# Rows gathered onto their own nodes' lanes in 28 dealt-out tiles, in place of a compacted list of 16 tiles or more

## What was changed

The list is gone. A needed node's rows go to the lane that the node has in `adjT`: the row's number is computed by three DVE operations on a chunk of tiles, and a node that isn't needed gets a number out of bounds, so that nothing is fetched for its lane. There are 28 tiles, each of up to 128 rows, and six slots; a slot is free as soon as ACT and DVE have read it. The columns of `adjT` aren't fetched again. The host deals the nodes out over tiles and lanes. The last two tiles are multiplied by the weights directly, the others in pairs get their scale by one set of small operations, and ACT applies it.

```diff
-CHUNKS = [(0, 4), (4, 8), (8, 16), (16, 24), (24, 32)]
-K1 = 5
-SURE = 16
-RING = 3
-ACT_COLS = (2304, 704)
+CHUNKS = [(0, 2), (2, 4), (4, 8), (8, 12), (12, 16), (16, 20), (20, 24), (24, 28), (28, 32)]
+RING = 6
+BUFS = 4
+DIRECT = (OTHERS - 2, OTHERS - 1)
+GROUPS = [(2 * u, 2 * u + 2) for u in range(OTHERS // 2 - 1)] + [(DIRECT[0], DIRECT[0] + 1), (LAST, LAST + 1)]
+ACT_COLS = 2560
...
         def _(pool):
...
+            for t in range(OTHERS):
+                pool.wait_ge(fetch_ready, t + 1)
+                if t < RING:
+                    pool.wait_ge(slot_cleared[t], 1)
                 else:
-                    fetch_rows(d, P)
-
-            fetched_tiles(pool, fetch_tile)
+                    pool.wait_ge(dve_taken, t - RING + 1)
+                    pool.wait_ge(act_summed, t - RING + 1)
+                at = bass.IndirectOffsetOnAxis(ap=fetch[:, t:t + 1], axis=0)
+                if t < LAST:
+                    nc.gpsimd.indirect_dma_start(
+                        out=slots[:, t % RING, :], out_offset=None, in_=table[:, :], in_offset=at,
+                        bounds_check=LAST * P - 1, oob_is_err=False).then_inc(got[t % RING], 16)
...
         def _(act):
...
+            def scale_tiles(u):
+                act.wait_ge(c_ready, u + 1)
+                for t in range(*GROUPS[u]):
+                    if t >= BUFS:
+                        act.wait_ge(tile_added, t - BUFS + 1)
+                    nc.scalar.activation(g[:, t % BUFS, :], relu[:, t % BUFS, :], ACT.Copy,
+                                         scale=c[:, t:t + 1]).then_inc(g_ready, 1)
...
+            for u, (t0, t1) in enumerate(GROUPS):
+                for t in range(t0, t1):
+                    sum_tile(t)
+                    if t == t0 and 0 < u <= IN_ORDER_FROM:
+                        scale_tiles(u - 1)
+                take_roots(u)
+                if u >= IN_ORDER_FROM and t0 < DIRECT[0]:
+                    scale_tiles(u)
...
         def _(dve):
...
+            def find_needed(k):
+                t0, t1 = CHUNKS[k]
+                s = slice(t0, t1)
                 dve.wait_ge(adjT_in[k], 16)
+                step(nc.vector.tensor_reduce(most[:, s], adjT[:, s, :], AX_X, ALU.max, apply_absolute_value=True))
+                step(nc.vector.scalar_tensor_tensor(out=picked[:, s], in0=most[:, s], scalar=0.0, in1=code[:, s],
+                                                    op0=ALU.is_gt, op1=ALU.mult))
+                nc.vector.tensor_scalar(fetch[:, s], picked[:, s], float(NONE), None,
+                                        ALU.add).then_inc(fetch_ready, t1 - t0)
+
+            def sum_columns(t, a, b, at):
+                half = (b - a) // 2
+                left, right = columns(t, a, a + half), columns(t, a + half, b)
+                return mark(nc.vector.scalar_tensor_tensor(out=left, in0=left, scalar=0.0, in1=right, op0=ALU.add,
+                                                           op1=ALU.add, accum_out=sum_dve[:, at:at + 1]))
+
+            def take_tile(t):
+                dve.wait_ge(got[t % RING], arrived(t))
+                read = mark(nc.vector.bn_stats(stats[:, t, :], x_rows(t)))
+                if t < LAST:
+                    sum_columns(t, ACT_COLS, N, t)
+                dve.wait_ge(dve_step, read)
+                step(nc.vector.bn_aggr(meanvar[:, t, :], stats[:, t, :]))
+                if t >= BUFS and t - BUFS < DIRECT[0]:
+                    dve.wait_ge(g_ready, t - BUFS + 1)
+                ins = nc.vector.tensor_scalar(relu[:, t % BUFS, :], x_rows(t), meanvar[:, t, 0:1], 0.0, ALU.subtract,
+                                              ALU.max)
...
+            def take_degrees(u):
+                t0, t1 = GROUPS[u]
                 s = slice(t0, t1)
...
+                    dve.wait_ge(act_summed, t1)
+                    dve.wait_ge(dve_step, steps[0])
+                    step(nc.vector.scalar_tensor_tensor(out=degree[:, s], in0=sum_dve[:, s], scalar=1.0,
+                                                        in1=sum_act[:, s], op0=ALU.add, op1=ALU.add))
...
+                step(nc.vector.scalar_tensor_tensor(out=product[:, s], in0=degree[:, s], scalar=FLOOR,
+                                                    in1=spread[:, s], op0=ALU.max, op1=ALU.mult))
+                step(nc.vector.reciprocal(inverse[:, s], product[:, s]))
+                nc.vector.scalar_tensor_tensor(out=inverse[:, s], in0=degree[:, s], scalar=FLOOR, in1=inverse[:, s],
+                                               op0=ALU.is_gt, op1=ALU.mult).then_inc(inverse_ready, 1)
+                dve.wait_ge(rooted, u + 1)
...
+            for t in range(OTHERS):
+                take_tile(t)
+                if t == GROUPS[u][1] - 1:
+                    take_degrees(u)
+                    u += 1
+                if t % 2 == 1 and MASKS_FIRST + t // 2 < len(CHUNKS) - 1:
+                    find_needed(MASKS_FIRST + t // 2)
...
         def _(pe):
...
+            def add_tile(t):
+                pe.wait_ge(g_ready, t + 1)
+                last = t == DIRECT[0] - 1
+                ins = add_nodes(t // HALF, g[:, t % BUFS, :], adjT[:, t, :], t % HALF == 0, last)
+                if not last:
+                    ins.then_inc(tile_added, 1)
...
+            for t in range(DIRECT[0]):
+                if t < len(SUM_CHUNKS) - 1:
...
+                        pe.wait_ge(adjT_in[t + 1], 16)
+                    column_sums(t)
...
+            weigh_direct(0)
+            weigh_second()
+            add_direct(0)
+            weigh_direct(1)
+            add_direct(1)
...
+def engine_of(partition):
+    return 8 * (partition // 64) + (partition // 4) % 8
...
 def other_nodes(core):
-    return np.flatnonzero(owner() != core)
+
+    others = np.flatnonzero(owner() != core).reshape(2, P, HALF)
+    partition = np.argsort(engine_of(np.arange(P)), kind="stable").reshape(CORES * 2, P // 16).T.reshape(P)
+    placed = np.empty((2, HALF, P), others.dtype)
+    placed[:, :, partition] = others.transpose(0, 2, 1)
+    return placed.reshape(OTHERS * P)
```

More of the change, by code:

```diff
@@ L41 @@
 OTHERS = TILES - OWN_TILES
[L42 to L48, removed]
-CHUNKS = [(0, 4), (4, 8), (8, 16), (16, 24), (24, 32)]
-EARLY_CHUNKS = 2
-ACT_CHUNK = 3
-K1 = 5
-SURE = 16
[L54 to L64, removed]
-RING = 3
-ACT_COLS = (2304, 704)
-LAST_ACT_COLS = (1536, 704)
+HALF = OTHERS // 2
+ROW = C + N
+LAST = OTHERS - 1
+LAST_HEAD = 2816
+CHUNKS = [(0, 2), (2, 4), (4, 8), (8, 12), (12, 16), (16, 20), (20, 24), (24, 28), (28, 32)]
+MASKS_FIRST = 3
+RING = 6
+BUFS = 4
+DIRECT = (OTHERS - 2, OTHERS - 1)
+GROUPS = [(2 * u, 2 * u + 2) for u in range(OTHERS // 2 - 1)] + [(DIRECT[0], DIRECT[0] + 1), (LAST, LAST + 1)]
+IN_ORDER_FROM = 11
+ACT_COLS = 2560
+LAST_ACT_COLS = (1536, 512)
+SUM_CHUNKS = [(4 * c, 4 * c + 4) for c in range(TILES // 4)]
+LOOPS_AT = 7
+NORM_OWN_AT = 8
+COLSUM_DONE_AT = 8
+TURN_AT = 9
+OWN_DEGREES_AT = 11
+SCALE_OWN_AT = 13
+ADD_OWN_AT = 15
+CLOSE_FIRST_AT = 15
+WEIGH_FIRST_AT = 18
+POOL_BLOCKS = 2
 EPS = 1e-5
@@ L96, in build_program @@
         adjT = sb("adjT", [P, TILES, OWN])
-        slots = sb("slots", [P, RING + 1, ROW])
+        slots = sb("slots", [P, RING, ROW])
         xs = sb("xs", [P, OWN_TILES, C])
[L99 to L102, removed]
+        g_own = y_sb = sb("own_rows", [P, OWN_TILES, C])
+        relu = sb("relu", [P, BUFS, C])
+        g = sb("g", [P, BUFS, C])
+        relu_turned = sb("relu_turned", [P, 2, KC * P])
@@ L160, in build_program @@
         consts_in = sem("consts_in")
[L161 to L162 removed]
+        got = [sem(f"got{s}") for s in range(RING)]
+        got_rest = sem("got_rest")
         pool_step = sem("pool_step")
         consts_ready = sem("consts_ready")
[L165 to L169, removed]
[L170 to L173 removed]
+        slot_cleared = [sem(f"slot_cleared{s}") for s in range(RING)]
+        fetch_ready = sem("fetch_ready")
+        act_step = sem("act_step")
+        dve_step = sem("dve_step")
+        act_summed = sem("act_summed")
+        dve_taken = sem("dve_taken")
+        inverse_ready = sem("inverse_ready")
+        rooted = sem("rooted")
+        c_ready = sem("c_ready")
+        g_ready = sem("g_ready")
+        tile_added = sem("tile_added")
+        loops_added = sem("loops_added")
         colsum_made = sem("colsum_made")
@@ L196, in build_program @@
         dinv_row_ready = sem("dinv_row_ready")
-        z_copied = sem("z_copied")
+        z_made = [sem(f"z_made{half}") for half in range(2)]
         z_ready = [sem(f"z_ready{half}") for half in range(2)]
-        last_columns_ready = sem("last_columns_ready")
+        first_weighed = sem("first_weighed")
+        columns_scaled = sem("columns_scaled")
+        direct_relu = sem("direct_relu")
+        relu_turn_made = sem("relu_turn_made")
+        relu_turned_ready = sem("relu_turned_ready")
+        weighed = sem("weighed")
+        direct_ready = sem("direct_ready")
         y_made = sem("y_made")
```

(182 more changed lines are left out.)

528 lines of the change are left out of this document (177 added, 351 removed).

## What the kernel has to compute

```python
h = jnp.maximum(_layernorm(x, axis=-1), 0.0)
A = adj + jnp.eye(N)                      # N = 4096
deg = A.sum(axis=1)
dinv = jnp.where(deg > 0, jax.lax.rsqrt(deg), 0.0)
A = A * dinv[:, None] * dinv[None, :]
R, D = h[:2048] @ weightr, h[2048:] @ weightd
out = A @ jnp.concatenate([R, D]) + bias
return x + leaky_relu(out, negative_slope=0.01)
```

## Baseline

| what | before |
|---|---|
| time, median of 3 runs (lowest to highest) | 177.74 us (176.75 to 179.06) |
| span of the profiled execution (slowest of 8 cores) | 174.3 us |
| spans of the 8 cores | 163.9 to 174.3 us |
| busy, share of the span: PE, DVE, ACT, POOL | 67%, 69%, 41%, 28% |
| moved by DMA, and mean rate | 50.04 MB, 287 GB/s |
| of it by the indirect fetches | 39.93 MB in 4672 packets |
| chain that ended last: DMA, DVE, PE, issue | 40%, 30%, 13%, 12% |

### Its profile

One profiled execution on the slowest core, in us unless ns is written; L12 is line 12 of the kernel. 1 busy time (PEld: TensorE's weight loads), 2 busy tenths in 40 slices (PEclk: granted clock), 3 DMA queues, 4 the chain that ended last, 5 costly groups with the idle time before them and its releaser, 6 DMA issues.

```text
span 174.3 us, 1450 instructions; the slowest of 8 cores (163.9 to 174.3 us)
## 1 busy us (share of the span) xinstructions
PE 116.1 (67%) x310; PEld 42.8 (25%) x310; DVE 119.7 (69%) x414; ACT 71.1 (41%) x131; POOL 49.6 (28%) x53
## 2 busy tenths in 40 slices
PE   0498499239944897647618099399569915794990
PEld 0012111032113221022202044044124502131870
DVE  5851780068999999967679987756697069964844
ACT  6600009140254472535345275362766027616330
POOL 8950085000004044403040404714404000405212
PEclk9999659966999579987555559969969996569697
DMA  5999999999998949999999999999999993077003
GB/s 192 274 302 335 323 335 324 334 343 325 339 319 292 393 142 400 307 287 363 339 324 360 323 361 313 353 352 341 290 374 324 348 311 148 0 245 326 4 2 120
DMA packets 6129, 50.04 MB, mean 287 GB/s; under 512 B 729, under 2 KB 986, under 8 KB 3422
## 3 DMA queue, kind: packets, MB, share of 16 engines
q0 software_dynamic: 4672, 39.93, 67.2%
q1 hardware_dynamic: 1442, 9.96, 17.5%
HBM read 49.60 MB, written 0.52 MB: 288 GB/s over the span
## 4 chain that ended last, share of the span: by engine, by line
DMA 40%; DVE 30%; PE 13%; issue 12%; SPq 1%; POOL 1%; ACT 0%; POOLq 0%; DVEq 0%
DMA adjT<-adjT 18%; DMA slots<-table_rest,fetch 17%; PE z_ps L678 7%; DMA slots<-table_head,fetch 5%; DVE slots L551 2%; DVE g L529 2%; DVE relu L545 2%; DVE stats L539 2%; DVE at_lane L456 2%; DVE rstd_half L564 2%; DVE c_half L568 2%; PE z_ps L767 1%; DVE slots L556 1%; DVE most L417 1%; PE y_ps L767 1%
## 5 line engine op out<-in xcount | busy, mean ns | idle before, releaser
L678 PE MATMUL z_ps<-slots,g 128*128 128x512 f32 x64 | 46.9, 878 | 33.3 <-DVE g L529 30.1
L369 ACT ACTIVATE slots<-slots 128x704 f32<-128x704 f32 (+2 forms) x34 | 48.6, 1430 | 28.7 <-DMA slots<-table_head,fetch 25.7
L303 POOL DMA_INDIRECT slots<-table_head,fetch x17 | 16.9, 997 | 103.4 <-PE z_ps L678 91.8
L655 PE MATMUL deg_ps<-adjT,ones 128*1 128x512 f32 x64 | 36.2, 724 | 6.6 <-DMA adjT<-adjT 6.6
L678 PEld LDWEIGHTS z_ps<-slots,g 128*128 128x128 f32 x64 | 15.3, 260 | 60.2 <-DVE g L529 40.1
L351 ACT ACTIVATE z_root<-z_inv 128x1 f32<-128x1 f32 (+1 forms) x35 | 6.9, 199 | 40.4 <-DVE z_inv L542 22.0
L417 DVE TENSOR_REDUCE most<-adjT 128x4 f32<-128x2048 f32 (+1 forms) x4 | 11.3, 2819 | 11.7 <-DMA adjT<-adjT 11.7
L539 DVE BATCH_NORM_STATS2 stats<-slots 128x6 f32<-128x256 f32 x17 | 7.2, 422 | 16.6 <-DMA slots<-table_head,fetch 9.7
L306 POOL DMA_INDIRECT slots<-table_rest,fetch x17 | 16.9, 997 | 4.6 <-issue 4.6
L556 DVE TENSOR_SCALAR_CACHE_REDUCE slots<-slots,sum_head 128x576 f32<-128x576 f32 x17 | 13.8, 812 | 3.0 <-DMA slots<-table_rest,fetch 2.5
L655 PEld LDWEIGHTS deg_ps<-adjT,ones 128*1 128x1 f32 x64 | 5.6, 94 | 34.4 <-issue 34.4
(11 more groups left out here) (108 smaller groups left out, 129.8 us busy)
## 6 DMA issues: line engine op xcount, KB each, us to landing
adjT<-adjT SPq DMA_DIRECT2D x3, 2048.0 KB, 23.3
adjT<-adjT SPq DMA_DIRECT2D x2, 1024.0 KB, 7.5
xs<-x_own SPq DMA_DIRECT2D x1, 512.0 KB, 11.2
w_sb<-weights SPq DMA_DIRECT2D x1, 512.0 KB
slots<-table_head,fetch POOLq DMA_INDIRECT x17, 10.4
slots<-table_rest,fetch POOLq DMA_INDIRECT x17, 11.9
out<-y_sb SPq DMA_DIRECT2D x2, 128.0 KB, 1.8
out<-y_sb SPq DMA_DIRECT2D x1, 256.0 KB, 2.1
```

The source lines that it names most:

```text
L303: nc.gpsimd.indirect_dma_start(out=slots[0:rows, slot_of(d), 0:HEAD], out_offset=None, in_=table_head[:, :], in_offset=at, bounds_check=OT ...
L369: nc.scalar.activation(columns, columns, ACT.Copy, accum_out=sum_act[:, d, k:k + 1]).then_inc(summed, 1)
L655: ins = pe.matmul(colsum_ps, ones[:, 0:1], adjT[:, t, :], start=(t == 0), stop=(t == TILES - 1))
L678: ins = pe.matmul(z_ps[:, half, k, :], g_rows[:, k * P:(k + 1) * P], columns, start=first, stop=False)
```

## On the chip

Slower: a run takes 4.9% more time than it did.

The changed kernel takes 186.56 us, median of 4 runs (185.31 to 187.34), against 177.84 us for the kernel before in the same session: a ratio of 1.0491, 95% interval 1.04 to 1.0582. It is slower, and outside the range of the prediction. The spans of the eight cores lie between 181.2 and 185.5 us; before they lay between 163.9 and 174.3 us, so the cores have come closer together at a longer time. The clock that TensorE was granted (as a share of full speed, 2.4 GHz) doesn't make it slower: its mean is 0.85 on the slowest core, and was 0.81 before.

The account below looks back on a forecast made before the run. The prediction took the kernel as bound by transfer where the change acts: 174.3 - 13 - 6 + 10 + 3, some 4 less in the tail, a span of 164, plus 3.4 for timed runs: 167 us, range 159 to 178.

Parts of the forecast that it names:

- bound by transfer: Kernel before, 60 to 90 us: 16 DMA engines 0.92 busy at 310 GB/s, DVE waiting longest for table rows.
- a hole before its last fetch: Kernel before, 148 to 165 us: DMA share 0.41, last fetch starting only when four matmuls end at 149.7 us.
- 4.2 MB less of columns: Indirect fetches: each needed row comes without its 512 columns (2 KB of 19 KB), saving 13 us at 330 GB/s.
- the hole of 6 us: Before the last fetch: six slots, each free once ACT and DVE have read it, should remove 6 us.
- engines filled unequally: Row traffic: skipped lanes leave the fullest of 16 DMA engines 10 to 15 rows more, returning 8 to 12 us.
- DVE and PE, estimated at 130 to 135 us of work: Whole kernel, 28 tiles: DVE about 135 us, PE 130 in all, both under the transfer's length but near it.
- some coupling must show: Whole kernel: DVE and PE work lies near the transfer's length, so 3 us are added.
- the tail: End of kernel: some 4 us less, as the second half is weighed before the last rows land.
- The other side: Between tiles: DVE and PE hold slots and buffers, DMA engines drain; 179 us; chance of slower 0.15.

## Looking back

### Why the prediction was wrong

The forecast was a gain: 167 us in a range of 159 to 178, from 177.8 us. The measured time is 186.6 us, a loss of 4.9%. The main cause: an engine's work on a tile is the same however few of its 128 lanes are filled, and the tiles went from 17 to 28. In the kernel before, a tile of 128 rows took 7.2 us from one to the next, about as long as its transfer takes (2.5 MB, 7.3 us at 343 GB/s), and the engines' work was hidden behind that. In the changed kernel the first 13 steps from tile to tile take 6.2 us each (24.6 to 105.1 us), at the pace of the transfer, and the next 13 take 4.2 us each (105.1 to 160.2 us), at the pace of ACT, DVE and PE and of their waits for each other, while the DMA engines are 0.65 busy. With 9.8 us for the last tile and 15.5 us behind it that is 24.6 + 80.5 + 55.0 + 9.8 + 15.5 = 185.4 us, the whole span. The two limits follow each other; they don't overlap.

What showed it: with the same program and bytes but the half-empty tiles first, the kernel took 175.5 us, 11 us less. With half of the bytes left out of the late tiles it took 185.9 us, no less; with half of them left out of the early tiles, 168.8 us. With half of ACT's sum left out of the late tiles it took 179.9 us; of the early tiles, 187.1 us. And the 13 late steps took 54 to 57 us on every core, whether their tiles held 40 to 70 rows, 75 to 102 (in the exchanged order) or half of the bytes.

Point by point:

- That the kernel before is bound by transfer, and has a hole before its last fetch: right. That 4.2 MB less of columns are worth 13 us: the bytes did go (50.0 to 45.8 MB on core 3), and where the transfer sets the pace a saving counts, but the kernel left that state at 105 us. Behind it bytes were worth nothing: 5.9 MB taken out there gave 0.6 us, inside the spread of the runs.
- That the hole of 6 us would go: one hole went, and a long stretch with a third of the DMA time unused came.
- That engines filled unequally would cost 10 us: not seen. While the transfer sets the pace the mean share is 1.00 at 343 GB/s (60 to 90 us). The Trainium skill, DMA: Bandwidth & Descriptors, section "The descriptor swizzle", gives the engine of a partition, for one 1 MiB transfer to 128 partitions, by the formula that the host code of the change uses to deal rows out evenly. The trace shows only the mean of the 16 engines: a mean of 1.00 fits with the formula and doesn't prove it.
- That DVE and PE, estimated at 130 to 135 us of work, stay under the transfer's length, "so some coupling must show; 3 us for that". This is the step that failed. The work was even overestimated (114.6 and 114.8 us busy), but a total says nothing of when it can be done: PE made no product of fetched rows before 42.9 us, and half of the tiles' work was left at 105 us. The prediction took all 28 tiles as alike, where core 7 has 87 rows in an early and 55.5 in a late one, and compared sums over the kernel where the larger of transfer and work in each stage counts. It also left out ACT, which is busy for 29.8 of the 43 us from 105 to 148, as much as DVE (29.3) and nearly as much as PE (31.6). The 13 late steps took 55.0 us where their transfer at 343 GB/s would take 37, and the step to the last tile 9.8 us where it would take 2.8: by this estimate the term was some 25 us and not 3.
- That the tail would be 4 us shorter: it was 15.5 us for 15.0 before. The last two tiles go through PE, ACT and DVE one after the other, whatever is done ahead of them.
- The other side was named, DVE and PE in order, each at over 80%, at 4.6 us a tile, 179 us, with a chance of 0.15. The cost was near for the late tiles (4.2 us), but DVE is 68% and PE 73% busy there and not over 80%, and the early tiles still cost 6.2 us.

Of the 4.2 us, 3.2 are the undisturbed pace of a pair of tiles (6.46 us, with two sums of 2.32 us on ACT, two scalings and a wait of 0.82 us for DVE in it). The rest, 1.0 us a step or 13 us in all, are stops, where one engine's program waits longer for another. One is DVE's wait of 5.3 us for PE's first sum, until 131.6 us. With that sum taken four tiles later the 13 steps of core 7 took 4.5 us less, of which 3.0 came back in the step to the last tile, and the core ended at 182.6 us in place of 185.5; the whole took 191.2 us, since PE then weighed the half later, and on another core that fell on a granted clock of 0.50, the 1.2 GHz level. That the order of the tiles alone gave 11 us shows that the stops by themselves aren't the cause, for they lie in the same places with either order. But 13 us is more than the 8.7 us by which the kernel is slower than before, so what it would do without any of them stays open; the others weren't tried.

### What to carry to other kernels

Before tiles are thinned out to save bytes, price a tile twice, by its transfer and by the instructions that run over it whatever it holds, and add up the larger of the two stage by stage, not the larger of two totals. Where tiles differ in bytes but not in work, their order is a lever of its own: light ones first let the transfer run ahead and full ones then drain it, and here it was worth 11 us without a changed instruction. A DMA share that falls while no engine is over 80% busy can be, as here, a chain of in-order programs that wait for each other; halve bytes and work separately, early and late, to see which stage each belongs to.

### What the runs showed of the hardware that I had not expected

- The profile's count of what was read from HBM includes lanes that were skipped. It says 71.83 MB for the changed kernel, which is 28 x 128 rows of 17,408 bytes (62.39 MB) and the 9.44 MB of the plain loads, while the packets hold 44.81 MB. With half of the bytes in 13 late tiles it fell by 13.63 MB to 58.20 MB, which is 13 x 128 rows of 8,192 bytes, while the packets held 5.9 MB less. The page of the changed kernel:

```profile
HBM read 71.83 MB, written 0.52 MB: 390 GB/s over the span
```

- A short operation of DVE stood for 3.41 us, where it takes 0.35, while POOL multiplied two tiles of columns. Timeline of both, 146 to 150 us, in the changed kernel:

```profile
146.10 3.41 DVE L346 TENSOR_SCALAR relu<-slots,meanvar 128x256 f32<-128x256 f32 x1
146.84 2.52 POOL L241 TENSOR_TENSOR adjT<-adjT,dinv_row 128x512 f32<-128x512 f32 x2
```

  The Trainium skill, GPSIMD Engine Reference, section "Specifications", says that POOL's interfaces to SBUF are shared with VectorE, with contention where DVE's instruction is in a two-port mode or has two inputs in SBUF. The trace fits with the sharing in part: DVE's operation ends 0.15 us behind POOL's, and all eight cores show the same pair of 3.4 and 2.5 us. But DVE's began 0.74 us ahead of POOL's recorded start, and at its usual length would have been over by then; spans on POOL are rough. No run here took POOL's operation away, so the cause isn't shown.
